# First attention of a two-layer transformer: five full pair items a group instead of six, misc-bank products moved and made in f16 halves

## The edit

In the first attention a group has five items instead of six. Items 0 and 1 keep their content. Items 2 and 3 get four blocks of maxima a head instead of three, and so 1024 elements instead of 768. Item 4 holds what is left for all four heads: maxima of query blocks 1 and 2 against key block 0, and scores of key block 2, 256 columns a head; its matmuls go in four parts, maxima and scores by turns. Weighing, normalisation, the copies of averages and the misc bank's uses move to other steps: the product from step 4 to step 2, the transposed context from 3 to 4. Queries, keys and values of batches 2 to 7 are made from f16 halves of weights and inputs (three passes) instead of one f32 product; the halves of the inputs are made by GpSimd in another order, those of the weights by ScalarE and VectorE. The store of one index a slot goes out in eight parts, one a group, instead of in one. Some steps of the gating move ahead by a few groups.

```diff
-NI = (6, 8)
+NI = (5, 8)
+QUADS = (3, 4)
 PSLOTS = 8
-SCORED = (2, 4)
...
-GENERIC = ({4: "A"}, {5: "A", 7: "B"})
-CONTEXTS = (3, 3)
-NORM = (3, 4)
+GENERIC = ({2: "A"}, {5: "A", 7: "B"})
+CONTEXTS = (4, 3)
+NORM = (4, 4)
 AV_OUT = (1, 2)
-WEIGH_AT = (1, 0)
+WEIGH_AT = ({0: 1, 1: 2, 3: 0}, {0: 2, 2: 3, 4: 0, 6: 1})
...
+def made(l, n):
+
+    G, p = divmod(n, NI[l])
+    return 16 * G + 2 * (p + 1) if l == 1 else 12 * G + (2, 4, 6, 8, 12)[p]
+
+
+def scored(l, n):
+
+    return 4 * (n + 1) if l == 1 else made(0, n)
...
-                    if l == 0 and (G, p) == (8, 0):
+                    if l == 0 and p == 3 and 8 <= G < 16:
                         act.wait_ge(cleared, 5)
+                        few = slice((G - 8) * SLOT_TILES // 8, (G - 7) * SLOT_TILES // 8)
                         with nc.allow_non_contiguous_dma(reason="one index per slot"):
-                            act.dma_start(rows.ap().rearrange("(k p) w -> p k w", p=P)[:, :, ROW - 1:ROW].bitcast(I32),
-                                          spare.unsqueeze(2)).then_inc(d_blank, 16)
+                            act.dma_start(rows.ap().rearrange("(k p) w -> p k w", p=P)[:, few, ROW - 1:ROW].bitcast(I32),
+                                          spare[:, few].unsqueeze(2)).then_inc(d_blank, 16)
...
-                        if l == 0 and p // 2 == 2:
-                            src, dst = src[:, :, 0:2 * P], dst[:, :, 0:2 * P]
                         nc.scalar.activation(dst, src, ACT.Exp, scale=1.0 / (QK_SCALE * QK_SCALE)).then_inc(a["exp_ok"], 1)
...
-                            src, dst = pair[:, :, 0:3 * P], dst[:, :, 12:15]
+                            dst = dst[:, :, 11:15]
                         else:
-                            src, dst = pair[:, :, 0:3 * P], dst[:, :, 7:12:2]
-                        src = src.rearrange("p h (k q) -> p h k q", q=P)
+                            dst = mx4[:, G % 2, :, 7:9].rearrange("p (j i) c -> p i j c", i=2)
+                            src = src.rearrange("p h (j q) -> p h j q", j=2)
...
-                    if l == 0 or b < 2:
+                    if b < 2:
                         return False
...
-                            last = mm(bank, w_proj[:, t, hw, :], xsplit[:, hx, b * S:(b + 1) * S], start=(k == 0), stop=(k == 2))
+                            last = mm(bank, w_halves[l][:, t, hw, :], xsplit[:, hx, b * S:(b + 1) * S], start=(k == 0), stop=(k == 2))
...
                     elif p // 2 == 1:
                         for h in range(2):
-                            block(h, slice(0, 3 * P), slice(3 * P, S), slice(0, 3 * P), **whole).then_inc(a["m_ps"], 1)
-                    else:
+                            block(h, slice(0, P), slice(2 * P, 3 * P), slice(P, 2 * P), **whole)
                         for h in range(2):
-                            block(h, slice(0, P), slice(P, 2 * P), slice(0, P), **whole)
-                        for h in range(2):
-                            block(h, slice(P, 3 * P), slice(2 * P, 3 * P), slice(0, 2 * P), **whole).then_inc(a["m_ps"], 1)
+                            block(h, slice(P, S), slice(3 * P, S), slice(0, 3 * P), **whole).then_inc(a["m_ps"], 1)
...
+                def last_maxima(n, hp):
+                    i, pair = slot_of(n // NI[0]), pair_of("M", 0, n)
+                    if hp == 0:
+                        take_ring("M", n)
                     else:
+                        pe.wait_ge(a["m_ps"], made(0, n) - 2)
+                    for qb in (1, 2):
+                        at = slice(2 * P * hp + (qb - 1) * P, 2 * P * hp + qb * P)
                         for h in range(2):
-                            block(h, slice(0, 2 * P), slice(2 * P, 3 * P), slice(2 * P, S), **whole).then_inc(a["s_ps"], 1)
+                            rows = slice(64 * hp + 32 * h, 64 * hp + 32 * h + 32)
+                            last = mm(pair[:, h, at], qst[rows, i, qb * P:(qb + 1) * P], kst[rows, i, 0:P], start=True, stop=True)
+                            if qb == 2:
+                                last.then_inc(a["m_ps"], 1)
+
+                def last_scores(n, hp):
+                    i, pair = slot_of(n // NI[0]), pair_of("S", 0, n)
+                    if hp == 1:
+                        take_ring("S", n)
+                    else:
+                        pe.wait_ge(a["s_ps"], scored(0, n) - 2)
+                    for h in range(2):
+                        rows = slice(64 * hp + 32 * h, 64 * hp + 32 * h + 32)
+                        mm(pair[:, h, 2 * P * hp:2 * P * (hp + 1)], kst[rows, i, 2 * P:3 * P], qst[rows, i, 2 * P:S],
+                           start=True, stop=True).then_inc(a["s_ps"], 1)
...
-                        if G + 2 < GT:
-                            score_max(NI[l] * (G + 2) + p)
+                        more, n_max, n = G + 2 < GT, NI[l] * (G + 2) + p, NI[l] * G + p
+                        if l == 0 and p == NI[0] - 1:
+                            if more:
+                                last_maxima(n_max, 0)
+                            if G >= 0:
+                                last_scores(n, 1)
+                            if more:
+                                last_maxima(n_max, 1)
+                            if G >= 0:
+                                last_scores(n, 0)
+                        else:
+                            if more:
+                                score_max(n_max)
+                            if G >= 0:
+                                score(n)
...
-                for quad in range(quads - 1 - l, quads):
+                for quad in range(QUADS[l] - 2, QUADS[l]):
                     weigh(GT - 1, quad)
```

More of the change, by code:

```diff
@@ L62, in generic @@
         table = {(1, "A"): ("v", 1), (2, "A"): ("q", 2), (3, "A"): ("k", 2)}
-        last = {(1, "A"): ("counts", 0), (2, "A"): ("weights0", 0), (3, "A"): ("weights1", 0)}
+        last = {(0, "A"): ("counts", 0), (1, "A"): ("weights0", 0), (2, "A"): ("weights1", 0)}
     else:
@@ L204, in program @@
         planes = lp[:, 1, 0, 0:2, :]
+        w_halves = (lp[:, 0, 1, :, :].rearrange("p k q -> p (k q)")[:, 0:6 * D].rearrange("p (t s n) -> p t s n", t=3, s=2), w_proj)
         lp_hi = sb("lp_hi", [P, KB, S], F16)
@@ L402, in fold_logs @@
                     if b >= 2:
-                        sp.wait_ge(a["s_ps"], SCORED[l] * NI[l] * NG * (b - 1))
+                        sp.wait_ge(a["s_ps"], scored(l, NI[l] * NG * (b - 1) - 1))
                     for half in range(2):
@@ L440, in _ @@
                         sp.wait_ge(a["spilled"], 48 * (b + 2))
-                        sp.wait_ge(a["s_ps"], SCORED[l] * NI[l] * NG * b)
+                        sp.wait_ge(a["s_ps"], scored(l, NI[l] * NG * b - 1))
                         for i in range(NG):
@@ L523, in _ @@
             for n in range(NI[0] * GT):
-                kind = n % NI[0] // 2
+                G, p = divmod(n, NI[0])
+                kind = p // 2
                 t = probs_of(n)
@@ L528, in _ @@
                     tiles = [t[:, h, :].rearrange("p (k q) -> p k q", k=KB)[:, 0:KB:KB - 1, :] for h in range(2)]
+                elif kind == 0:
+                    tiles = [t[:, :, 0:P]]
                 else:
-                    tiles = [t[:, :, 0:P]]
+                    tiles = [t.rearrange("p i (j q) -> p (i j) q", j=2)[:, :, 0:P]]
                 for t in tiles:
                     last = gp.affine_select(out=t, in_=t, compare_op=ALU.is_ge, fill=0.0, base=0,
-                                            pattern=[[0, 2], [1, P]], channel_multiplier=-1)
+                                            pattern=[[0, t.shape[1]], [1, P]], channel_multiplier=-1)
                 last.then_inc(a["sel_ok"], 1)
-                b, step = divmod(n // (NI[0] // 2) - 2 * NG, 5)
-                if 0 <= b < B and n % (NI[0] // 2) == 0 and step < 2:
+                turn, step = divmod(2 * G + p // 3, 5)
+                b = (turn + 2) % B
+                if turn < B and p in (0, 3) and step < 2:
                     cols = slice(b * S, (b + 1) * S)
@@ L541, in _ @@
                     else:
-                        pool.wait_ge(x0_ok, 2 * b + 1)
+                        pool.wait_ge(x0_ok, 2 * turn + 1)
                         gp.tensor_tensor(xsplit[:, 1, cols], xnT[:, cols], xsplit[:, 0, cols], ALU.subtract).then_inc(x0_ok, 1)
@@ L563, in rows_out @@
                 if b == 0:
-                    pool.wait_ge(d_blank, 16 * (1 + SLOT_TILES // 3))
+                    pool.wait_ge(d_blank, 16 * (8 + SLOT_TILES // 3))
                 elif b >= 2:
@@ L743, in values_out @@
                     nc.scalar.activation(vexp[:, b % 2, :, :, 0:HD], m0[:, :].rearrange("p (k h d) -> p k h d", k=KB, h=NH),
-                                         ACT.Copy, scale=(1.0, 1.0 / W_SCALE)[l]).then_inc(a["v_ok"], 1)
+                                         ACT.Copy, scale=1.0 / W_SCALE).then_inc(a["v_ok"], 1)
                 def maxima_out(G):
@@ L853, in attention_scalar @@
                         tiles_out(l, b)
```

(67 more changed lines are left out.)

4 lines of the change are left out of this document (2 added, 2 removed).

## The computation

```python
xn = _layernorm(x)
qkv = (xn @ Wqkv + bqkv).reshape(B, S, 3, H, D)       # B, S = 8, 512; H, D = 16, 8
q, k, v = (qkv[:, :, 0], qkv[:, :, 1], qkv[:, :, 2])
scores = jnp.einsum('bthd,bshd->bhts', q, k / np.sqrt(D)) + causal_mask
attention = jax.nn.softmax(scores, axis=-1)
out = jnp.einsum('bhts,bshd->bthd', attention, v).reshape(B, S, E) @ Wout + bout
x = x + out + _L0_ffn_ref(xn, ...)                    # 8 experts, two chosen, weighed by counts
xn = _layernorm(x)
x = x + _L1_attn_ref(xn, ...) + _L1_ffn_ref(xn, ...)  # same shape, scores with a penalty; shared and routed experts
```

## Baseline

| what | us |
|---|---|
| median of 3 runs | 1175.9 (1168.7 to 1177.8) |
| profiled execution, time | 1171.0 |
| profiled execution, span | 1169.3 |
| TensorE busy in the span | 1019.6 (87%) |
| VectorE busy | 873.8 (75%) |
| ScalarE busy | 766.0 (66%) |
| GpSimd busy | 451.0 (39%) |

### Its profile

The page is one execution under the profiler, slowest core; times in us unless marked ns, Lnnn a source line. Parts: engine busy times, 40 slices in busy tenths (PEclk is TensorE's granted clock), DMA queues, the critical chain, the costliest instruction groups (busy, mean ns, idle before and its releaser), DMA issues.

```text
span 1169.3 us, 22864 instructions
## 1 busy us (share of the span) xinstructions
PE 1019.6 (87%) x8504; PEld 448.0 (38%) x8504; DVE 873.8 (75%) x1315; ACT 766.0 (66%) x1077; POOL 451.0 (39%) x673
## 2 busy tenths in 40 slices
PE   3788888888877896768989999999999999899996
PEld 2523332333232453622222222222222222699865
DVE  4667766777776598698878888888888761588877
ACT  1146655666665312656868888888888767799985
POOL 2023333334333880130444644242424232177750
PEclk9569998999998898559989999999999999999998
DMA  6302092112200440310120403030303102333335
GB/s 171 117 2 71 23 86 85 54 53 85 85 22 26 127 144 29 98 36 2 37 64 20 118 20 109 15 105 19 101 22 98 28 28 82 112 92 95 92 104 155
DMA packets 98365, 82.88 MB, mean 71 GB/s; under 512 B 22385, under 2 KB 90737, under 8 KB 98257
## 3 DMA queue, kind: packets, MB, share of 16 engines
q1 hardware_dynamic: 78288, 70.92, 21.1%
q0 software_dynamic: 4544, 9.38, 2.4%
q10 hardware_dynamic: 15424, 1.11, 1.6%
HBM read 38.24 MB, written 34.49 MB: 62 GB/s over the span
## 4 chain that ended last, share of the span: by engine, by line
PE 68%; DVE 22%; ACT 3%; issue 3%; ACTq 1%; DMA 1%; SPq 1%; DVEq 0%; POOL 0%
PE av L1644 16%; DVE mx L1176 13%; PE ring L1610 10%; PE ring L1562 8%; PE ring L1598 6%; PE ring L1810 4%; PE misc L1506 4%; PE ring L1752 3%; PE ring L1825 3%; PE misc L1489 2%; DVE parts L1122 1%; PE ring L1786 1%; PE av L1427 1%; PE ring L1571 1%; PE misc L1454 1%
## 5 line engine op out<-in xcount | busy, mean ns | idle before, releaser
L1176 DVE TENSOR_REDUCE mx<-ring 128x2 f32<-128x1024 f32 (+2 forms) x448 | 504.7, 1146 | 130.8 <-PE ring L1562 128.2
L903 ACT ACTIVATE probs<-ring 128x1024 f32<-128x1024 f32 (+1 forms) x448 | 427.8, 963 | 211.2 <-PE ring L1598 111.9
L1644 PE MATMUL av<-probs,wx 128*32 128x512 f32 (+3 forms) x2048 | 237.8, 549 | 3.6 <-ACT av_s L757 1.8
L1598 PE MATMUL ring<-qst,kst 32*128 32x512 f16 (+3 forms) x1024 | 170.9, 353 | 54.3 <-DVE mx L1176 50.7
L532 POOL TENSOR_SCALAR_AFFINE_SELECT probs<-probs 128x256 f32<-128x256 f32 x256 | 101.6, 409 | 261.5 <-ACT probs L903 260.2
L1562 PE MATMUL ring<-kst,qst 32*128 32x128 f16 (+3 forms) x1408 | 172.4, 311 | 7.1 <-DVE mx L1176 6.9
L1610 PE MATMUL ring<-lp,fold 128*64 128x512 f16 x1024 | 162.5, 398 | 0.0
L1562 PEld LDWEIGHTS ring<-kst,qst 32*128 32x128 f16 x1408 | 52.8, 95 | 203.7 <-issue 162.9
L678 POOL DMA_INDIRECT routed_y<-pw,probs x78 | 87.7, 1124 | 46.3 <-DVE pw L1370 23.5
L645 POOL TENSOR_TENSOR big<-big,lp_hi 128x512 f16<-128x512 f32 x32 | 37.8, 1181 | 175.2 <-ACT lp_hi L803 175.1
L1598 PEld LDWEIGHTS ring<-qst,kst 32*128 32x128 f16 x1024 | 43.3, 92 | 112.0 <-DVE mx L1176 97.8
(11 more groups left out here) (226 smaller groups left out, 1479.0 us busy)
## 6 DMA issues: line engine op xcount, KB each, us to landing
qk_parts<-parts SPq DMA_DIRECT2D x48, 256.0 KB, 2.7
qst<-qk_parts SPq DMA_DIRECT2D x64, 128.0 KB, 2.5
kst<-qk_parts SPq DMA_DIRECT2D x64, 128.0 KB, 2.6
probs<-slot_rows SPq DMA_DIRECT2D x39, 130.0 KB, 2.2
slot_rows<-w_rows SPq DMA_DIRECT2D x26, 193.5 KB, 2.7
weight_halves<-lp SPq DMA_DIRECT2D x8, 512.0 KB, 3.0
lp<-lp_hi SPq DMA_DIRECT2D x16, 256.0 KB, 3.8
lp<-big SPq DMA_DIRECT2D x16, 256.0 KB, 4.6
```

Of the source, the lines that this page charges most:

```text
L903: nc.scalar.activation(dst, src, ACT.Exp, scale=1.0 / (QK_SCALE * QK_SCALE)).then_inc(a["exp_ok"], 1)
L1176: vec.tensor_reduce(dst, src, AX.X, ALU.max).then_inc(a["m_ok"], 1)
L1598: return mm(pair[:, h, to], kst[rows[h], i, k], qst[rows[h], i, q], **flags)
L1644: mm(av[32 * j:32 * j + 32, q:q + width], vexp[:, b % 2, kb, HG * g + j, :], t[:, h, at:at + width], start=quad == 0, stop=quad == NI[l] / ...
```

## Measured

The edit saved 3.8% of the run time.

The kernel takes 1129.9 us, median of 4 runs (1126.5 to 1130.9), against 1174.2 us for the kernel before (median of 4 runs, 1168.7 to 1177.8): ratio 0.962, 95% interval 0.9592 to 0.9648. The gain is 44 us where 17 were forecast.

A forecast was written before the change was run, and what follows sets the result against it. The prediction took TensorE as the fullest engine of the first attention, 43.8 of 50 us, with short gaps from ring waits. 24 us gross less a third left about 17 us, giving 1159 us, range 1143 to 1173.

The forecast's parts named there:

- the saved step of six: First attention: one step of six goes with two ring visits, saving 10 us of start-up and 5 us of ring waits.
- moving the misc bank's uses: First attention: query and key products moved off the wait for the normalisation save up to 0.4 us each, 5 us in all.
- give-back of a third: Taken off the 24 us gross for items holding banks longer, one more weighing behind the last group and extra small matmuls.
- The f16 product: Query and key products: three f16 passes take about 0.8 us against 1.12 in f32, so twelve save 4 us.
- The index store in eight parts should move nothing: Index store split in eight: no gain expected, since no engine's share sags where the store ran.
- The strongest way to the other side: First attention: TensorE waits for each 1.22 us reduction, adding 22 us, kernel 1198 us; chance of slower 0.11.

## Afterwards

### Why the prediction was wrong

The direction was right and the size was not: 17 us forecast, 44 measured (1174.2 to 1129.9 us, ratio 0.962), outside the range of 1143 to 1173 us.

**The main cause is the new place of the transposed context and the normalisation on the two engines' queues, and the sum had no term for it.** Before, VectorE's normalisation came right after the maxima of step 3, while the context that it reads stood on TensorE behind a weighing of 1.07 us. VectorE idled at the reciprocal, 1.2 us in the group looked at and 56.9 us in 32 waits, with all later maxima reductions queued behind it, and TensorE got its ring banks late. With only the three places changed (product to step 2, context and normalisation to step 4), still six items and f32 products, the kernel took 1147.0 us: 25 to 27 us, the largest part of the 44. Its groups without any product, in which neither the product's place nor its type has a part, fell from 9.32 to 8.54 us. With the product alone in an early step (step 1) the kernel took 1179.5 us, 6 us more than before. So the gain hangs on context and normalisation. How much the product in step 2 adds next to them was not run by itself.

The way from the wait to the gain is shown only in part. With nothing but the context put ahead of the weighing in step 3 the kernel took 1161.4 us, 11 us less, and VectorE's waits at the reciprocal from 79 to 346 us fell from 43.3 to 8.6 us; but its waits for maxima matmuls rose from 29.5 to 57.8, and groups without a product gained only 0.18 us. That the other 14 us come from step 4, which has no weighing and in which VectorE is still reducing while the context is made, is read from the trace and was not tested apart.

The clean groups (undisturbed, at a granted clock of 1.00) give the shares without the luck of the clock. For the first 23 groups, 12 with queries or keys, 6 with values and 5 without a product, their times add up to 219.0 us before. With the context ahead of the weighing they add up to 210.0, with the three places 202.8, with the f16 halves besides 197.9, and in the changed kernel 190.5. So of 28.5 us the three places give 16.2, the halves 4.9 and the five items 7.4. Five items alone give 0.3 (218.7 us).

**The step that failed: the prediction held that the saved step of six is the main gain, 15 of its 24 us gross, and put moving the misc bank's uses at TensorE's 0.4 us wait per product alone, 5 us.** The misc bank is the one PSUM bank that the transposed maxima, the products and the contexts use in turn. Five items with its uses in their old order, f32 products and one index store took 1173.7 us, no gain (ratio 1.0004). Its groups without a product gained 0.57 us, but those with queries or keys went from 9.57 to 10.06: the product, now in the last step, is followed at once by the next group's transposed maxima, which waited 1.0 us for VectorE to free the bank (11.8 us in 12 waits). One more group lost 7.0 us to the index store and the last eight groups 3.6, while fewer dips of the granted clock (in two of the first 23 groups instead of eight) gave about 10 back. On top of the new places and the f16 halves, the rest of the change does pay: 1143.2 to 1129.9 us, 13 us, with clean groups down from 8.54 to 8.17 and from 8.67 to 8.32. That 0.35 us a group, 11 us in 32, is near what the prediction had left of 15 after its give-back of a third. The index store in parts is in those 13 us too, and the gating that moved takes some back (both below). The term was about right; it was not the main one, and it needed the other edit.

**The wait for the normalisation was seen from the wrong engine.** The prediction counted TensorE's wait at the product, 0.4 us in groups that have one. The same normalisation held up VectorE for 1.2 us and more in every group. VectorE was busy 33.4 of 50 us and so was taken for an engine with room, but its idle time stood ahead of work that TensorE was waiting for.

**The f16 product: the local saving was right, the kernel's was not.** It takes 0.82 us against 1.12, the 0.8 forecast, and a clean group with a product is 0.29 us shorter. With f32 products put back the changed kernel takes 1130.4 us against 1129.9, no difference. In the profiled executions the 5 us of 18 groups are lost again where the granted clock fell and in the gating groups: groups 8, 12 and 30 are 1.1, 1.1 and 0.9 us longer with f16, at mean clocks of 0.81 and 0.82 where f32 had 1.00, and groups 24 and 25 are 2.1 us longer. With f32 two other groups dipped, 2 us, and the rest was made up behind the first attention, for a reason that stays open. The Trainium skill (FP8 and Floating Point Precision, section TensorE Precision Notes) has f32 as four passes through the array. An estimate with that: matmuls of 512 and 128 columns take 384 and 219 ns in the trace before, so start-up is 0.16 us and a pass of 512 columns 0.22; 0.16 + 4 x 0.22 = 1.04 us, and the trace's 1.12 agrees roughly.

**"The index store in eight parts should move nothing" was wrong.** With one store in the changed kernel it took 1134.2 us, 4 us more. The store is one 39 KB transfer of single indices and lands after 17.5 us; meanwhile a 4 KB transfer that TensorE needs took 11.3 us on the chain of work that ended last, and that group lasted 15.2 us instead of 9.1. In eight parts each lands after 3 to 4 us. In the kernel before, TensorE waited only 1.8 us for that 4 KB transfer, so of the 44 us the parts gave nearer 2 than 4; this is an estimate from that wait. No sag of an engine's share over 50 us shows a stall of a few us; the issue's time to landing did, 18.0 us in the profile before.

**Two terms were not in the sum at all.** In the trace before, eight of the first 23 groups have a mean granted clock of 0.84 or 0.85 and are 1.2 to 1.6 us longer than their like, 11 us together; after, two have, 2 us together. That is 9 us more gain, and no run shows what brought it. Against it, the gating work (the choice of experts) that moved to groups 24 and 25 stretches them to 13.2 and 13.6 us, 10 us over a clean pair; before, two of its steps fell in one group of 14.7 us, 5 us over. Read from the starts of the copies of averages, one a group, the first 23 groups gained 39.1 us and the last eight only 2.2.

**The strongest way to the other side showed only with the old places.** The prediction feared that full items, which hold their banks 0.27 us longer, make TensorE wait for maxima. From 79 to 346 us these waits were 25.0 us before, 33.9 with five items in the old places, and 21.5 in the changed kernel, whose reductions start on time. The kernel did not come near the 1198 us of that fear.

**Two sums of the prediction don't add up as written.** 24 us less a third is 16, not 17. Five waits of 0.27 us less the 0.47 us a group of the step saved (15 us over 32 groups) are 0.9 us a group and 28 us, not 0.7 and 22. Neither changes the outcome.

### What to carry to other kernels

Read the waits of the engines that are not the fullest, and ask of each what stands behind it in that engine's queue: here an idle of 1.2 us and more on VectorE, 67% busy, stood ahead of reductions that fed TensorE, and moving what it waited for gave the largest part of the gain. The length of a wait is not its price: with the context merely put first, 35 us less of this wait made the kernel 11 us faster. When a reader on one engine follows a product of another, put the product ahead of long independent work or move the reader past something useful of its own; here three constants were worth 25 to 27 of 1174 us, while cutting a step without them was worth none. Look at a transfer's time from issue to landing, not only at its bytes: 39 KB of single words held up a 4 KB transfer on the path.

### What the runs showed of the hardware

- A store of 4-byte indices, 39 KB in one transfer, took 15.1 to 18.0 us to land in seven kernels, and in one of them a 4 KB transfer from another queue took 11.3 us while it ran; in the changed kernel parts of 5 KB landed in 3.0 us each.
- TensorE's granted clock fell from 1.00 (2.4 GHz) to 0.50 (1.2 GHz) for a few us in some groups, and which groups these were changed with small edits. In the trace before it read 1.00 up to 200 us, when TensorE had been busy 0.79 of the last us and stood in a wait of 0.44 us for maxima, then 0.63 over the next us and 0.50 from 201 to 203 us:

```profile
199.00:200.00 1.00, 0.79 (x8) 0.21 (x6) 0.78 (x2) 1.00 (x3) 0.41 (x1) 1.00 0.50 140
200.00:201.00 1.00, 0.77 (x8) 0.33 (x12) 1.00 (x2) 0.90 (x2) 0.12 (x1) 0.63 0.22 62
201.00:202.00 1.00, 1.00 (x8) 0.00 (x0) 0.04 (x1) 0.93 (x1) 0.64 (x2) 0.50 0.00 0
```

  In the slow stretch a weighing took 1.94 us instead of 1.07. In the next group TensorE had the same 0.44 us wait and kept its clock, so what brings a fall on is not settled here; with the last item's matmuls in another order the kernel took 1136.0 us against 1129.9, mostly for such groups.
